# The second group of x by DMA transposes, edge weights' high half on VectorE, eight matmuls on zeros ahead, node_w's load later

**Trace summary.** One profiled execution on the slowest core, in us unless ns is written; L12 is line 12 of the kernel. 1 busy time (PEld: TensorE's weight loads), 2 busy tenths in 40 slices (PEclk: granted clock), 3 DMA queues, 4 the chain that ended last, 5 costly groups with the idle time before them and its releaser, 6 DMA issues.

```text
span 970.1 us, 17103 instructions
## 1 busy us (share of the span) xinstructions
PE 954.2 (98%) x5280; PEld 514.3 (53%) x5280; DVE 744.6 (77%) x1896; ACT 612.1 (63%) x763; POOL 183.1 (19%) x495
## 2 busy tenths in 40 slices
PE   7999999999999999999999999999999999999996
PEld 5565555555555555555555555555554454444475
DVE  6789889898898988889898898988892534455376
ACT  5688887887888887878888878888861000000010
POOL 1110233132331314313132231314130000000000
PEclk9999999999999999999999999999999999999998
DMA  8879999998899989889998898989794244323401
GB/s 199 235 176 256 248 221 247 208 247 228 218 239 206 244 219 255 221 201 244 207 254 221 212 243 207 242 220 255 133 215 87 61 103 104 86 57 85 103 23 36
DMA packets 367845, 181.10 MB, mean 187 GB/s; under 512 B 348352, under 2 KB 357568, under 8 KB 357568
## 3 DMA queue, kind: packets, MB, share of 16 engines
q1 hardware_dynamic: 367536, 180.65, 76.6%
q10 hardware_dynamic: 272, 0.00, 0.0%
HBM read 72.35 MB, written 20.97 MB: 96 GB/s over the span
## 4 chain that ended last, share of the span: by engine, by line
PE 85%; DVE 3%; issue 1%; DMA 1%; ACT 1%; SPq 0%; DVEq 0%
PE s_E L492 30%; PE s_O L505 21%; PE s_E L550 19%; PE s_O L507 10%; PE s_E L542 2%; PE s_E L634 1%; PE s_E L608 1%; DVE s_junk L1016 1%; DMA s_PT<-s_X 0%; DMA s_PT<-s_M 0%; DVE s_M L1104 0%; PE s_E L560 0%; SPq L327 0%; ACT s_M L784 0%; DVE s_X L1116 0%
## 5 line engine op out<-in xcount | busy, mean ns | idle before, releaser
L492 PE MATMUL s_E<-s_hT,s_hI 128*128 128x512 f16 x1536 | 336.9, 379 | 0.1
L505 PE MATMUL s_O<-s_sup,s_PT 128*128 128x512 f16 x1024 | 334.6, 379 | 0.6 <-DMA s_PT<-s_X 0.6
L507 PE MATMUL s_O<-s_sup,s_PT 128*128 128x256 f16 x1024 | 279.1, 273 | 0.0
L492 PEld LDWEIGHTS s_E<-s_hT,s_hI 128*128 128x128 f16 x1536 | 150.1, 98 | 178.2 <-DVE s_piecemax L1104 0.6
L550 PE MATMUL s_E<-s_M,s_hT 128*128 128x512 fp8e4 x880 | 194.0, 379 | 0.0
L784 ACT ACTIVATE s_M<-s_M,s_negmax 128x1024 f32<-128x1024 f32 x128 | 145.5, 1137 | 47.9 <-DVE s_negmax L1111 47.9
L505 PEld LDWEIGHTS s_O<-s_sup,s_PT 128*128 128x128 f16 x1024 | 100.2, 98 | 121.7 <-issue 1.0
L1104 DVE CUSTOM_DVE_ANT_0 s_M<-s_E,s_negs 128x1024 f32<-128x1024 f32 x128 | 156.4, 1222 | 0.3 <-issue 0.3
L1016 DVE SCALAR_TENSOR_TENSOR s_junk<-s_A 128x1024 f16<-128x1024 f32 x128 | 155.8, 1218 | 0.0
L794 ACT ACTIVATE s_M<-s_M 128x1024 f16<-128x1024 f32 x96 | 101.5, 1057 | 61.3 <-DVE s_M L1116 54.2
L550 PEld LDWEIGHTS s_E<-s_M,s_hT 128*128 128x128 f16 x880 | 86.1, 98 | 98.5
(11 more groups left out here) (149 smaller groups left out, 714.1 us busy)
## 6 DMA issues: line engine op xcount, KB each, us to landing
s_A<-in_adj_dram SPq DMA_DIRECT2D x64, 1024.0 KB, 5.1
adj<-s_U SPq DMA_DIRECT2D x16, 1024.0 KB, 5.1
s_x<-in_x_dram SPq DMA_DIRECT2D x8, 512.0 KB, 4.9
out_dram<-s_A SPq DMA_DIRECT2D x32, 128.0 KB, 1.7
s_PT<-s_M SPq DMA_TRANSPOSE x96, 4.5
s_PT<-s_X SPq DMA_TRANSPOSE x32, 4.4
s_M<-adj SPq DMA_TRANSPOSE x17, 6.8
s_PT<-in_L_gnn_edge_w_dram SPq DMA_DIRECT2D x1, 256.0 KB, 5.0
```

The lines of the kernel that those rows point to most:

```text
L492: last = nc.tensor.matmul(E[w % NE][:, half * CH:(half + 1) * CH], hI[:, b, s, k, :], hT[:, m, k, col:col + CH], start=(n == 0), stop=(n = ...
L505: nc.tensor.matmul(O[b][:, :], PT[:, w, t * P:(t + 1) * P], sup[:, j, :], start=(j == 0), stop=False)
L507: last = nc.tensor.matmul(O[b][:, 0:D], PT[:, w, PC + t * P:PC + (t + 1) * P], sup[:, j, 0:D], start=False, stop=(j == NB - 1))
```

**Timings so far.**

| what | value |
|---|---|
| time, median of 3 | 973.76 us (973.39 to 974.48) |
| the profiled execution's own time | 971.95 us |
| its span, first to last instruction | 970.1 us |
| PE busy | 954.2 us (98%) |
| DVE busy | 744.6 us (77%) |
| ACT busy | 612.1 us (63%) |
| share of PE in the chain that ended last | 85% |
| mean granted TensorE clock | 0.997 |

**Reference program.**

```python
def layer0(x, adj, weight, bias, node_w, edge_w):
    node_att = softmax(x @ node_w, axis=0)
    h = x @ edge_w
    e = where(adj > 0, h @ h.T, NEG_BIG)
    edge_att = softmax(e, axis=1)
    return adj * (node_att * edge_att) @ (x @ weight) + bias

def layer1(H, adj, W, b):
    A = adj + eye(n); d = A.sum(axis=0) ** -0.5
    return tanh((d[:, None] * A * d[None, :]) @ H @ W.T + b)

x = layernorm(x + layer0(x, adj, weight, bias, node_w, edge_w))
x = layernorm(x + layer1(x, adj, W, b))
```

**Modification.** Group 1 of x is scaled by ScalarE, split by VectorE and turned by two DMA transposes, issued between the loads of groups 2 and 3; its 8 transposes on TensorE are gone. The low half's transposes of all groups have semaphores of their own (`xl_loaded`), and `project_h` takes its two terms with the high half of x first, alternating between the two banks. The rooms for the split halves move by one group, and group 7 takes the room of group 1. The high half of the edge weights is made by VectorE in place of ScalarE. ScalarE issues node_w's load after it has waited for group 0 of x. Eight matmuls of 512 columns on zeros stand ahead of TensorE's first transposes, and VectorE clears their operand first.

```diff
     LEAD = 6
+    WARM = 8
     GR = CH // P
...
         edge_loaded = sem("edge_loaded")
+        edge_high = sem("edge_high")
+        zeros_ready = sem("zeros_ready")
         w_loaded = sem("w_loaded")
...
         xt_loaded = [sem(f"xt_loaded{g}") for g in range(NG)]
+        xl_loaded = [sem(f"xl_loaded{g}") for g in range(NG)]
         wt_loaded = sem("wt_loaded")
...
             def transpose_group(g):
-                sp.wait_ge(x_high, g - 1)
-                sp.dma_start_transpose(xT[g][:, 0, :, :, :].rearrange("p r k n -> p (r k) n"), xs[g - 2][:, 0, :]
+                sp.wait_ge(x_high, g)
+                sp.dma_start_transpose(xT[g][:, 0, :, :, :].rearrange("p r k n -> p (r k) n"), xs[(g - 1) % NX][:, 0, :]
                                        ).then_inc(xt_loaded[g], 16)
-                sp.wait_ge(x_split, g - 1)
-                sp.dma_start_transpose(xT[g][:, 1, :, :, :].rearrange("p r k n -> p (r k) n"), xs[g - 2][:, 1, :]
-                                       ).then_inc(xt_loaded[g], 16)
+                sp.wait_ge(x_split, g)
+                sp.dma_start_transpose(xT[g][:, 1, :, :, :].rearrange("p r k n -> p (r k) n"), xs[(g - 1) % NX][:, 1, :]
+                                       ).then_inc(xl_loaded[g], 16)
             def refill_adj(i, h, source):
...
             load_group(2)
+            transpose_group(1)
             load_group(3)
...
             terms = [(k, s, m) for k in range(KD) for s, m in ((0, 0), (0, 1), (1, 0))]
-            def turn_second():
-
-                pe.wait_ge(x_loaded[1], 16)
-                for r in range(GR):
-                    for k in range(KD):
-                        last = nc.tensor.transpose(E[1][:, (r * KD + k) * P:(r * KD + k + 1) * P],
-                                                   x1[:, GR + r, k * P:(k + 1) * P], turn_eye)
-                last.then_inc(x0_turned, 1)
-
             def project_h(g):
-                if g == 1:
-                    pe.wait_ge(x0_split, 3)
-                else:
-                    pe.wait_ge(xt_loaded[g], 32)
+                pe.wait_ge(xt_loaded[g], 16)
                 if g >= 2:
                     pe.wait_ge(h_split, g - 1)
-                for m in range(KD):
-                    for n, (k, s, t) in enumerate(terms):
+                low_last = [(k, s, t) for s, t in ((0, 0), (1, 0), (0, 1)) for k in range(KD)]
+                for n, (k, s, t) in enumerate(low_last):
+                    if n == 2 * KD:
+                        pe.wait_ge(xl_loaded[g], 16)
+                    for m in range(KD):
                         last = nc.tensor.matmul(E[g % 2][:, m * CH:(m + 1) * CH], edge16[:, s, k, m * P:(m + 1) * P],
...
             def project_first():
+                pe.wait_ge(zeros_ready, 1)
+                for _ in range(WARM):
+                    nc.tensor.matmul(E[0][:, 0:CH], junk[:, 0, 0:P], junk[:, 0, 0:CH], start=True, stop=True)
                 pe.wait_ge(eye_ready, 1)
...
                     last.then_inc(x0_turned, 1)
-                pe.wait_ge(w_high, 1)
+                pe.wait_ge(edge_high, 1)
                 first_terms = [(k, s, t) for s, t in ((0, 0), (1, 0), (0, 1)) for k in range(KD)]
...
             project_first()
-            turn_second()
             pe.wait_ge(w_split, 2)
...
             pool.wait_ge(b_loaded[1], 16)
-            pool.wait_ge(x_split, NG - 2)
+            pool.wait_ge(x_split, NG - 1)
             add_bias(0)
...
                 act.wait_ge(x_loaded[g], 16)
-                nc.scalar.activation(xs[g - 2][:, 0, :], x1[:, g * GR:(g + 1) * GR, :].rearrange("p r d -> p (r d)"),
+                if g > NX:
+                    act.wait_ge(xt_loaded[g - NX], 16)
+                    act.wait_ge(xl_loaded[g - NX], 16)
+                nc.scalar.activation(xs[(g - 1) % NX][:, 0, :], x1[:, g * GR:(g + 1) * GR, :].rearrange("p r d -> p (r d)"),
                                      ACT.Copy, scale=X_SCALE).then_inc(x_high, 1)
...
                                      ACT.Copy, scale=X_SCALE).then_inc(x0_high, 1)
+            act.wait_ge(x_loaded[0], 16)
             act.dma_start(w0n[:, :, D:D + 1], node_w.rearrange("(k p) d -> p k d", p=P),
                           allow_slow_non_contiguous=True).then_inc(node_loaded, 16)
-            act.wait_ge(edge_loaded, 16)
-            nc.scalar.activation(edge16[:, 0, :, :], edge_sb, ACT.Copy, scale=EDGE_SCALE).then_inc(w_high, 1)
             high_x0(0)
...
             nc.scalar.activation(w0n16[:, 0, :, :], w0n, ACT.Copy, scale=W0_SCALE).then_inc(w_high, 1)
-            act.wait_ge(x0_turned, 3)
-            nc.scalar.activation(xT[1][:, 0, :, :, :].rearrange("p r k n -> p (r k n)"), E[1], ACT.Copy, scale=X_SCALE
-                                 ).then_inc(x0_high, 1)
+            high_x(1)
             high_x(2)
...
             high_h(7)
-            for g in range(4, 8):
-                act.wait_ge(xt_loaded[g], 32)
+            for g in range(3, 7):
+                act.wait_ge(xt_loaded[g], 16)
+                act.wait_ge(xl_loaded[g], 16)
             act.wait_ge(a_loaded[0], 16)
...
             def low_x(g):
-                dve.wait_ge(x_high, g - 1)
+                dve.wait_ge(x_high, g)
                 nc.vector.scalar_tensor_tensor(
-                    out=xs[g - 2][:, 1, :], in0=x1[:, g * GR:(g + 1) * GR, :].rearrange("p r d -> p (r d)"),
-                    scalar=X_SCALE, in1=xs[g - 2][:, 0, :], op0=ALU.mult, op1=ALU.subtract).then_inc(x_split, 1)
+                    out=xs[(g - 1) % NX][:, 1, :], in0=x1[:, g * GR:(g + 1) * GR, :].rearrange("p r d -> p (r d)"),
+                    scalar=X_SCALE, in1=xs[(g - 1) % NX][:, 0, :], op0=ALU.mult, op1=ALU.subtract).then_inc(x_split, 1)
             def low_h(g):
...
                 carry_eye.then_inc(eye_ready, 1)
-            def low_w(n, halves, whole, scale):
-                dve.wait_ge(w_high, n + 1)
+            def low_w(high, halves, whole, scale):
+                dve.wait_ge(high, 1)
                 nc.vector.scalar_tensor_tensor(out=halves[:, 1, :, :], in0=whole, scalar=scale,
...
                     scalar=X_SCALE, in1=xT[0][:, 0, :, k, :], op0=ALU.mult, op1=ALU.subtract).then_inc(x0_split, 1)
+            nc.vector.memset(junk[:, 0, 0:CH], 0.0).then_inc(zeros_ready, 1)
             make_eye()
-            low_w(0, edge16, edge_sb, EDGE_SCALE)
+            dve.wait_ge(edge_loaded, 16)
+            nc.vector.tensor_scalar(edge16[:, 0, :, :], edge_sb, EDGE_SCALE, None, ALU.mult).then_inc(edge_high, 1)
+            low_w(edge_high, edge16, edge_sb, EDGE_SCALE)
             low_x0(0)
             low_x0(1)
-            low_w(1, w0n16, w0n, W0_SCALE)
-            dve.wait_ge(x0_high, 3)
-            nc.vector.scalar_tensor_tensor(
-                out=xT[1][:, 1, :, :, :].rearrange("p r k n -> p (r k n)"), in0=E[1], scalar=X_SCALE,
-                in1=xT[1][:, 0, :, :, :].rearrange("p r k n -> p (r k n)"), op0=ALU.mult, op1=ALU.subtract
-                ).then_inc(x0_split, 1)
+            low_w(w_high, w0n16, w0n, W0_SCALE)
+            low_x(1)
             low_x(2)
```

**Estimate beforehand.** TensorE was taken to bound the opening, busy 29.02 of 29.10 us, with the DMA engines as full. Early gains were lost waiting for node_w; scores 1.7 us later gave 973.8 + 1.7, 975.5 us, range 972.4 to 978.2.

**Outcome.** About level: a run takes 0.17% more time than it did.

The changed kernel takes 974.77 us, the median of 22 runs (973.98 to 977.33); the kernel before, on the same chips, takes 973.44 us (22 runs, 972.16 to 974.48). The ratio is 1.0017, 95% interval 1.0011 to 1.0023: slower by 0.17%, 1.3 to 1.7 us. The profiled execution took 974.92 us, its span 973.1 us. That is 3.0 us above the first trace of before.

A forecast was written before the change was run, and what follows sets the result against it.

The forecast's parts named there:

- the chain of waits: Opening: node_w delays group 0's support, then group 1's scaling, transposes and later loads; scores about 1.7 us later.
- the support of group 0 would wait for node_w: Opening: node_w, issued near 5.7 us, lands near 10.2, so this support starts near 11.7 us, as before.
- the early gains: Opening: group 1's 8 TensorE transposes go, 1.04 us; zero matmuls and earlier edge weights give about 1 us more.
- group 1's high transpose would land near 15.2 us and its projection end near 17.8: Group 1, opening: high transpose lands 3.3 us after issue; projection ends near 17.8 instead of 17.0 us, 0.8 us lost.
- the loads of groups 3 and 4 stand behind these transposes: Load queue: group 3 issued near 14.6, lands near 19.5 us; the last transpose goes out about 3 us later.
- the size of what comes behind group 1: From group 1's projection, ending 0.8 us late, to the scores, about 1.7 us later than at 40.7 us.
- The other end: Starting point of the sum: kernel before at 973.8 us, its scores starting at 40.7 us.
- Starting each projection with the high half: Projections in the opening: hides about 1 us of the last transpose's delay of about 3 us.

**Why the prediction held, and where a step missed.**

The forecast was 975.5 us, about 1.7 us more than before, with chances of 0.42 for slower by over 0.2% and 0.41 for within it. Measured are 974.77 us against 973.44, a ratio of 1.0017 (1.0011 to 1.0023): slower, and within 0.2%. The traces show most of the chain of waits that was forecast; that its sum came so near is partly luck, as two of its errors offset each other.

The main cause of the slowdown is that node_w's load waits for group 0 of x, and that group 1's scaling stands behind it on ScalarE. node_w landed at about 9.6 us (issued 4.27, 5.3 us to landing), ScalarE stood idle 2.47 us for it, and group 1's first transpose, with every later load and transpose of SyncE's queue, went out only at 11.28 us, while the DMA engines moved 0 GB/s from 9.5 to 12 us. With that one wait ahead of node_w's load taken away the changed kernel took 973.10 us, ratio to before 1.0000 (0.9991 to 1.0009), and the scores of the first row tile, with which the opening ends, started at 41.62 in place of 43.28 us. With node_w left late, and only group 1 scaled and split ahead of the weights that need node_w, it took 972.26 us, ratio 0.9991 (0.9982 to 1.0000), scores at 40.90 us, although TensorE still waited 1.70 us for those weights.

Point by point:

- That the support of group 0 would wait for node_w and lose the early gains was right: forecast from about 11.7 us, measured 11.09, after 1.32 us of waiting. Two inputs were off, in opposite directions: node_w's load was put at 5.7 us with 4.5 to landing, and went out at 4.27 and took 5.3. The ScalarE page of the Trainium skill (ScalarE: Activation LUTs, What ACT_TABLE_LOAD costs) gives about 1.28 us for a table load. The trace agrees, 1.28 us. It also shows a cost that the forecast left out: the load used to run at 1.27 us, and behind the new wait it runs at 4.83, so that ScalarE takes group 0 out of PSUM only at 6.12 us. It is not what made the kernel slower: in the kernel with group 1 scaled first the load ran at 4.82 us as well, and no time was lost.
- That group 1's high transpose would land near 15.2 us and its projection end near 17.8 was nearly right: TensorE took it up at 14.67 and went on to the support at 17.27.
- That the loads of groups 3 and 4 stand behind these transposes was right: group 3 was issued at 14.06 (forecast 14.6), ScalarE waited for it until 18.53 (19.5), and the last transpose went out at 38.43, 3.9 us later than in the first trace of before (3) and 2.5 us later than in the second. But this order is not the main cause: the kernel with node_w first and the one with group 1 scaled first both keep it, and lost nothing. With the two loads put ahead of group 1's transposes and nothing else, the kernel took 974.22 us, ratio 1.0015 (1.0006 to 1.0024); node_w landed 1.0 us later among them. With node_w first as well it was 972.50 us, ratio 1.0000 (0.9990 to 1.0009).
- The step that missed is the size of what comes behind group 1. The forecast let the projection of group 1 end 0.8 us later than before and the scores start 1.7 us later than at 40.7 us, so 0.9 us for the loads in between and the two more transposes. (It did not add that up: a last transpose 3 us late, with 1 us hidden, would give 2.0 us, not 1.7.) Measured against the first trace of before, that projection made way for the support 0.17 us later (17.27 us, against the 17.10 us in the row below) and the scores started 2.6 us later (43.28 us): 2.4 us for that step, 1.84 us of it in the two waits for group 2's transposes. The forecast had no term for their landing. Issued behind the loads of groups 3 and 4 they took 6.1 and 6.4 us to land, where in the trace of before they took 3.3 and 3.1; with these loads put ahead of them they took 3.5 and 3.4 us, and TensorE did not wait for them.

```profile
17.10 1.50 PE L438 MATMUL s_O<-s_PT,s_M 128*128 128x257 f16 x12
```

- The other end was off the other way, and that this saved the sum is luck. The first trace of before, from which the forecast counted, took 971.95 us against a median of 973.76; a second trace of the same kernel, 973.15 us, has its scores at 41.89 us, and from there the changed kernel's are only 1.4 us later. Its first projection took 4.50 us, in the first trace 3.39, in the changed kernel 2.91 behind the matmuls on zeros; and TensorE began to turn group 0 of x at 4.58 us, where it had waited until 5.63 and 5.43 us with node_w beside it, a gain that the forecast did not have. Against the second trace the changed kernel is 0.8 us ahead at the support of group 1 (17.27 against 18.07 us) and loses 2.2 us behind it.
- Starting each projection with the high half let group 2's run its first 8 matmuls in a wait that ended at 23.83 us. What this is worth was not measured alone, nor were the edge weights on VectorE.

**What to carry to other kernels.**

Where several engines work in fixed orders, a small transfer can cost what stands behind its consumer. Here 1 KB that was needed only for a weight column held up a queue of 512 KB loads and transposes, because an independent activation stood behind it; putting that activation ahead took the ratio from 1.0017 to 0.9991, where issuing the load earlier took it to 1.0000 (their intervals overlap). And one trace of a kernel is one sample: hold the profiled execution's own time beside the median before differences of a microsecond are counted from it.

**What the runs showed of the hardware that was not expected.**

- A small load held up a large one on another queue. In the four traces with node_w issued at once (both of before, the changed kernel with node_w first, and that with the loads of groups 3 and 4 ahead of group 1's transposes too) TensorE first has group 0 of x at 5.63, 5.43, 5.49 and 5.46 us; in the four where node_w waits, group 0 is there by 4.24 to 4.27. Group 0's own load, from its row, took 4.8 us to land in the first trace of before and 3.5 in the changed kernel; in the changed kernel with node_w first, which differs in nothing else, it took 4.6:

```profile
DMA to landing us min/median/max: 4.8/4.8/4.8
```

```profile
DMA to landing us min/median/max: 3.5/3.5/3.5
```

  node_w moves 1 KB in 272 packets. The Trainium skill's DMA: Bandwidth & Descriptors, Issuing engines are not separate DMA queues, says that transfers started by different engines run on the same 16 DMA engines and interleave; the traces agree, in both directions: node_w took 4.3 to 4.5 us to land when issued first, and 5.3 to 6.4 us in the midst of the loads of x.
- Matmuls ran at half rate in stretches whose granted clock reads 1.00. In the second trace of before the 512-column matmuls of the first projection have a median of 634 ns and follow each other at 0.43 us, which is the level of 1.2 GHz (512 columns in 0.43 us), where later ones take 379 ns at 0.22 us, the level of 2.4 GHz. The window over the first of them (the columns after POOL's are the granted clock, the DMA share and the GB/s) reads 1.00:

```profile
7.37:9.00 1.63, 1.63 (x5) 0.51 (x5) 1.63 (x4) 1.12 (x2) 0.00 (x0) 1.00 1.11 351
```

  TensorE had been idle for the first 5.4 us and had then run the eight transposes of group 0 (1.94 us). The eight matmuls on zeros ran at the low rate themselves (3.60 us), and behind them the first projection took 2.75 to 2.93 us in five of the six kernels that have them, and 3.92 us in the one with node_w first and the two loads ahead. They were not taken away alone, so their part of this is not shown.
